# Latents and output stage of an MLA layer: transposes on TensorE, one PSUM set for the output projection

**Trace summary.** One profiled execution on the slowest core, in us unless ns is written; L12 is line 12 of the kernel. 1 busy time (PEld: TensorE's weight loads), 2 busy tenths in 40 slices (PEclk: granted clock), 3 DMA queues, 4 the chain that ended last, 5 costly groups with the idle time before them and its releaser, 6 DMA issues.

```text
span 3309.0 us, 42022 instructions; the slowest of 8 cores (3267.4 to 3309.0 us)
## 1 busy us (share of the span) xinstructions
PE 2921.1 (88%) x15746; PEld 1370.8 (41%) x15746; DVE 1146.2 (35%) x1679; ACT 1199.9 (36%) x1336; POOL 257.2 (8%) x302
## 2 busy tenths in 40 slices
PE   1797988889784978599999979999999999999999
PEld 0343444445342433243444434444444444444444
DVE  2554777777562332234444423222100000000010
ACT  0334666666562222165555547555300000000000
POOL 0002222122210000000000000111100000000110
PEclk9778999999897987699999999999999999999999
DMA  9995999999999888999989998888632222222442
GB/s 198 250 219 99 179 174 182 179 173 179 186 164 169 223 236 222 243 293 291 291 280 290 293 219 287 279 279 276 228 102 76 76 76 76 77 77 76 127 143 86
DMA packets 520774, 626.54 MB, mean 189 GB/s; under 512 B 415856, under 2 KB 415856, under 8 KB 496768
## 3 DMA queue, kind: packets, MB, share of 16 engines
q1 hardware_dynamic: 504512, 570.04, 65.0%
q0 software_dynamic: 16064, 53.82, 7.4%
HBM read 440.01 MB, written 102.76 MB: 164 GB/s over the span
## 4 chain that ended last, share of the span: by engine, by line
PE 40%; DMA 11%; issue 3%; ACT 2%; DVE 1%; SPq 1%; POOL 0%; ACTq 0%; DVEq 0%; POOLq 0%
PE ps L1231 22%; PE ps L1253 18%; DMA stg<-w_p 11%; ACT Bs L1134 2%; DVE gpart L1171 1%; SPq L1051 0%; SPq L1064 0%; ACT wq L1130 0%; DVE wq L1153 0%; POOL y L1107 0%; ACT L1130 0%; DVE BB L1164 0%; DVEq L1152 0%; ACTq L1124 0%; SPq L1057 0%
## 5 line engine op out<-in xcount | busy, mean ns | idle before, releaser
L1231 PE MATMUL ps<-BB,wq 128*128 128x512 bf16 x5632 | 1236.2, 383 | 58.0 <-DVE wq L1153 58.0
L1231 PEld LDWEIGHTS ps<-BB,wq 128*128 128x128 bf16 x5632 | 553.6, 99 | 740.2 <-issue 91.9
L1253 PE MATMUL ps<-wq,h_sb 128*128 128x512 bf16 x2816 | 608.1, 379 | 0.0
L1253 PEld LDWEIGHTS ps<-wq,h_sb 128*128 128x128 bf16 x2816 | 275.5, 98 | 332.2
L1130 ACT ACTIVATE wq<-stg,tcol 128x2048 bf16<-128x2048 f32 x132 | 264.2, 2001 | 389.5 <-DMA stg<-w_p 259.0
L1153 DVE TENSOR_TENSOR wq<-wq,Bs 128x2048 bf16<-128x2048 bf16 x132 | 161.8, 1226 | 632.7 <-ACT Bs L1134 632.7
L673 ACT ACTIVATE gb<-gb 128x1024 f32<-128x1024 f32 x178 | 189.1, 1062 | 335.7 <-DMA gb<-w_p 333.7
L658 PE MATMUL ps<-wo,ot 128*128 128x512 bf16 x1024 | 261.6, 425 | 51.4 <-DMA ot<-BB 50.5
L1119 ACT ACTIVATE dump<-ps 128x1024 f32<-128x1024 f32 x88 | 89.2, 1014 | 595.5 <-PE ps L1231 595.5
L1147 DVE TENSOR_TENSOR h_sb<-dump,ps 128x1024 bf16<-128x1024 f32 x88 | 107.1, 1217 | 557.9 <-PE ps L1231 557.9
L1134 ACT ACTIVATE Bs<-stg,tcol 128x2048 bf16<-128x2048 f32 x132 | 262.2, 1987 | 0.0
(11 more groups left out here) (81 smaller groups left out, 2047.1 us busy)
## 6 DMA issues: line engine op xcount, KB each, us to landing
gb<-w_p SPq DMA_DIRECT2D x264, 512.0 KB, 6.1
stg<-w_p SPq DMA_DIRECT2D x132, 1024.0 KB, 11.0
w1qT<-wq SPq DMA_DIRECT2D x44, 512.0 KB, 9.1
w2qT<-wq SPq DMA_DIRECT2D x44, 512.0 KB, 9.8
w3qT<-wq SPq DMA_DIRECT2D x44, 512.0 KB, 9.2
wq<-w1qT SPq DMA_DIRECT2D x44, 512.0 KB, 3.3
wq<-w2qT SPq DMA_DIRECT2D x44, 512.0 KB, 3.3
wq<-w3qT SPq DMA_DIRECT2D x44, 512.0 KB, 3.4
```

Source lines behind the costliest of these rows:

```text
L1231: ins = e.matmul(px(m, c)[:, hf * 512:(hf + 1) * 512] .rearrange("p (a b) -> p a b", b=128), w[:, kc * 128:(kc + 1) * 128], BT[:, t0 // 12 ...
L1253: ins = e.matmul(pu(tl), h_sb[:, c * FT + tl * 128: c * FT + (tl + 1) * 128], w[:, ci * 512:(ci + 1) * 512], start=(c == 0), stop=(c == HC ...
```

**Starting point.**

| | before |
|---|---|
| time, median of 3 runs (lowest to highest) | 3301.01 us (3292.03 to 3402.42) |
| profiled execution, own time | 3310.53 us |
| its span on the slowest core (of 3267.4 to 3309.0) | 3309.0 us |
| TensorE busy | 2921.1 us, 88% |
| VectorE, ScalarE busy | 1146.2 us, 1199.9 us |
| DMA bytes, mean rate | 626.54 MB, 189 GB/s |
| chunk sums on ScalarE, `gb` activations (L673) | 178, 1062 ns each |
| output projection's matmuls (L658) | 1024, from 1060.6 to 1376.4 us |

**Reference program.**

```python
# per core: x [2048, 2048] f32; layernorm has no gain; 16 heads, 128 plain + 64 rotary dims
n = layernorm(x)
kv = rmsnorm(n @ w_dkv, g_kv);  k_rope = rope(n @ w_ukrope)
q = rmsnorm(n @ w_dq, g_q) @ w_uq          # split into q_nope, rope(q_rope)
k_nope, v = kv @ w_uknope, kv @ w_uv
attn = softmax(causal((q_nope k_nope^T + q_rope k_rope^T) / sqrt(192)))
x = x + concat_heads(attn @ v) @ w_o       # the output projection
# then the feed-forward: _quantize(w) needs gamma = mean(abs(w)) of each whole matrix first
m = layernorm(x)
x = x + (sigmoid(m @ q(w1).T) * (m @ q(w2).T)) @ q(w3).T
```

**Modification.** TensorE transposes the normalised tile, the head outputs and the second layernorm's result, 16 blocks of 128x128 each, into PSUM; ScalarE and VectorE copy one half each to SBUF. The DMA transposes of these three are gone (those of `L` and of the attention's `PT` stay). In the latents, no chunk is summed; the output stage has 15 times 6 chunks. The rotary tables are loaded at the third tile, and the first head's weights after the first tile's matmuls. The first two tiles' matmuls are interleaved by quarters of `wlat`. The output projection has one set of four PSUM banks, and the other four take transposes. The blocks of `w_o` are loaded one per attention step. The order of the slots for the next head's q and k is q, q, q, q, k, k, k, k.

```diff
-ABS_LAT = 2
-ABS_OUT = 4
+ABS_OUT = 6
...
-    for t in range(NT):
-        lat[t] = list(range(c, c + ABS_LAT))
-        c += ABS_LAT
...
-    for n in range(14):
+    for n in range(15):
         out[n] = list(range(c, c + ABS_OUT))
...
-    return ("q" if i % 2 == 0 else "k", h + 1, i // 2)
+    return ("q" if i < 4 else "k", h + 1, i % 4)
...
             for t in range(NT):
-                e.wait_ge(s_nm, t + 1)
-                if t >= 3:
-                    e.wait_ge(s_lat, t - 2)
-                e.dma_start_transpose(
-                    xT[t % 3][:, :].rearrange("p (a b) -> p a b", b=128),
-                    lt[t % 2][:, :]).then_inc(s_xT[t % 3], 16)
                 if t + 3 < NT:
                     xload(t + 3)
+                if t == 2:
+                    e.dma_start(cos_sb[:, :], qc_hbm.ap()).then_inc(s_cs, 16)
+                    e.dma_start(sin_sb[:, :], qs_hbm.ap()).then_inc(s_cs, 16)
...
-                e.wait_ge(s_on, n + 1)
-                e.dma_start_transpose(
-                    BB[:, t * 2048:(t + 1) * 2048]
-                    .rearrange("p (a b) -> p a b", b=128),
-                    lo[n % 2][:, :]).then_inc(s_bb[n % 2], 16)
...
+            def xtrans(t):
+                e.wait_ge(s_nm, t + 1)
+                for hf in range(2):
...
+                    pb = ps[:, PP + 512 * hf:PP + 512 * hf + 512].bitcast(BF16)
+                    for k in range(8):
+                        kc = 8 * hf + k
+                        ins = e.transpose(
+                            pb[:, k * 128:(k + 1) * 128],
+                            lt[t % 2][:, kc * 128:(kc + 1) * 128],
+                            idn_sb[:, :])
+                    ins.then_inc(s_xp, 1)
...
+            xtrans(0)
+            xtrans(1)
+            e.wait_ge(s_xa, 2)
+            e.wait_ge(s_xv, 2)
+            for q in range(4):
+                e.wait_ge(s_wl[q], 16)
+                for t in range(2):
+                    latents(t, 4 * q, 4 * q + 4)
+            xtrans(2)
+            for t in range(2, NT):
+                if t + 1 < NT:
+                    xtrans(t + 1)
+                e.wait_ge(s_xa, t + 1)
+                e.wait_ge(s_xv, t + 1)
+                e.wait_ge(s_tok, t - 1)
+                latents(t, 0, KC)
...
                 for q in range(4):
-                    if n >= 2:
-                        e.wait_ge(s_ad, 4 * (n - 2) + q + 1)
+                    if n >= 1:
+                        e.wait_ge(s_ad, 4 * (n - 1) + q + 1)
                     for kc in range(KC):
                         ins = e.matmul(
-                            ps[:, o0 + q * 512:o0 + (q + 1) * 512],
+                            ps[:, q * 512:(q + 1) * 512],
                             ot[n % 3][:, kc * 128:(kc + 1) * 128],
                             wo[kc][:, q * 512:(q + 1) * 512],
                             start=(kc == 0), stop=(kc == KC - 1))
                     ins.then_inc(s_wp, 1)
+                    if q == 0 and 1 <= n and n + 1 < NT:
...
+                        for hf in range(2):
+                            half_transpose(BB, TILES[n + 1] * 2048, hf,
+                                           4 + hf).then_inc(s_tt, 1)
+                    if q == 2 and n >= 1:
+                        ln_transpose(n - 1)
...
             for n in range(NT):
+                chunks = OUT_ABS.get(n, [])
+                if 1 <= n and n + 1 < NT:
+                    e.wait_ge(s_tt, 4 + 2 * n)
+                    e.activation(ot[(n + 1) % 3][:, 1024:2048],
+                                 ps[:, 5 * 512:6 * 512].bitcast(BF16), AF.Copy
+                                 ).then_inc(s_ta, 1)
+                for c in chunks[:3]:
+                    absum(c)
+                if n >= 1:
+                    ln_evac(n - 1)
+                for c in chunks[3:]:
+                    absum(c)
                 e.wait_ge(s_ob, n + 1)
                 c = 60 + 2 * (n % 2)
                 e.activation(stat[:, 64 + n % 2:65 + n % 2],
                              stat[:, c + 1:c + 2], AF.Sqrt,
                              bias=cst[:, 0:1]).then_inc(s_os, 1)
-                for c in OUT_ABS.get(n, []):
-                    absum(c)
+            ln_evac(NT - 1)
```

More of the change, by code:

```diff
@@ L37, in _chunk_schedule @@
     lat, att, out = {}, {}, {}
-    for t in range(NT):
-        lat[t] = list(range(c, c + ABS_LAT))
-        c += ABS_LAT
     for s in range(NS):
-        h, i = divmod(s, 8)
-        if h < 15 and i in (1, 2, 3, 5, 6, 7):
+        if s < 120 and s % 8 not in (0, 4):
             att[s] = [c]
             c += 1
-    for n in range(14):
+    for n in range(15):
         out[n] = list(range(c, c + ABS_OUT))
@@ L241, in build @@
     s_x = [sem(f"x{i}") for i in range(3)]
-    s_xT = [sem(f"xT{i}") for i in range(3)]
+    s_xp, s_xa, s_xv = sem("xp"), sem("xT_act"), sem("xT_dve")
     s_L = [sem(f"L{i}") for i in range(4)]
@@ L261, in build @@
     s_xo = [sem(f"xo{i}") for i in range(4)]
-    s_ot = [sem(f"ot{i}") for i in range(3)]
+    s_tt, s_ta, s_tv = sem("ot_pe"), sem("ot_act"), sem("ot_dve")
     s_wp, s_ad, s_ob = sem("wp"), sem("ad"), sem("ob")
@@ L265, in build @@
     s_xw = [sem(f"xw{i}") for i in range(4)]
-    s_bb = [sem(f"bb{i}") for i in range(2)]
+    s_lt, s_la, s_lv = sem("ln_pe"), sem("ln_act"), sem("ln_dve")
     def chunk_src(c):
@@ L299, in _ @@
                 xload(t)
[L300 to L303, removed]
             for t in range(NT):
-                e.wait_ge(s_nm, t + 1)
-                if t >= 3:
-                    e.wait_ge(s_lat, t - 2)
-                e.dma_start_transpose(
-                    xT[t % 3][:, :].rearrange("p (a b) -> p a b", b=128),
-                    lt[t % 2][:, :]).then_inc(s_xT[t % 3], 16)
                 if t + 3 < NT:
                     xload(t + 3)
+                if t == 2:
+                    e.dma_start(cos_sb[:, :], qc_hbm.ap()).then_inc(s_cs, 16)
+                    e.dma_start(sin_sb[:, :], qs_hbm.ap()).then_inc(s_cs, 16)
                 if t >= 2:
                     ltrans(t - 2)
-                if t + 1 < NT:
-                    for c in LAT_ABS[t + 1]:
-                        gload(c)
             ltrans(NT - 2)
@@ L322, in _ @@
                 gload(c)
[L324 to L328, removed]
-                e.dma_start_transpose(
-                    ot[n % 3][:, :].rearrange("p (a b) -> p a b", b=128),
-                    BB[:, t * 2048:(t + 1) * 2048]
-                ).then_inc(s_ot[n % 3], 16)
             def xoload(n):
@@ L355, in _ @@
                     xoload(1)
[L356 to L360, removed]
             xoload(2)
@@ L365, in _ @@
                 gload(c)
-            out_c = [c for n in range(14) for c in OUT_ABS[n]][2:]
+            out_c = [c for n in range(15) for c in OUT_ABS[n]][2:]
             for n in range(NT):
-                if n + 3 < NT:
-                    otrans(n + 3)
-                for c in out_c[4 * n:4 * n + 4]:
+                t = TILES[n]
+                for c in out_c[ABS_OUT * n:ABS_OUT * n + ABS_OUT]:
                     gload(c)
-                t = TILES[n]
                 e.wait_ge(s_ad, 4 * (n + 1))
@@ L377, in _ @@
                     xoload(n + 3)
-                e.wait_ge(s_on, n + 1)
-                e.dma_start_transpose(
-                    BB[:, t * 2048:(t + 1) * 2048]
-                    .rearrange("p (a b) -> p a b", b=128),
-                    lo[n % 2][:, :]).then_inc(s_bb[n % 2], 16)
             for i in range(4):
                 e.wait_ge(s_xw[i], 64)
-            for i in range(2):
-                e.wait_ge(s_bb[i], 128)
         @blk.gpsimd
@@ L401, in whload @@
                             ).then_inc(s_wh[h % 2], 16)
+            e.wait_ge(s_lat, 1)
             wrload(0)
@@ L460, in _ @@
                         qassemble(h + 1)
-                elif h == 12:
+                if h >= 12 and h + 1 < H:
+                    qassemble(h + 1)
+                if h == 12:
                     e.wait_ge(s_ed, SD[("r", 3, 7)])
-                    woload(0)
-                    woload(1)
+                    for k in (0, 1):
+                        e.wait_ge(s_sC, 8 * h + 4 + 3 * k)
+                        woload(k)
                 elif h == 13:
-                    woload(2)
-                    woload(3)
+                    for k in (2, 3):
+                        e.wait_ge(s_sC, 8 * h + 4 + 3 * (k - 2))
+                        woload(k)
                 elif h == 14:
                     e.wait_ge(s_qr, 48)
[L470 to L476, removed]
+                    for k in (4, 5, 6, 7):
+                        e.wait_ge(s_sC, 8 * h + 2 * k - 6)
+                        if k == 6:
+                            e.wait_ge(s_sa, SA[("q", 15, 3)])
+                        woload(k)
+            for k in range(8, KC):
+                e.wait_ge(s_sC, 120 + k - 8)
+                if k == 10:
+                    e.wait_ge(s_sa, SA[("k", 15, 3)])
```

(135 more changed lines are left out.)

**Forecast.** The prediction took DMA engines to bound the latents and, in the output stage, the wait for transposed heads with a chunk and root loop behind it; 40 + 10 + 10 = 60 us saved gave 3240 us, range 3195 to 3290.

**After the run.** Run time went up by 1.1%.

The changed kernel is slower: 3331.8, 3338.39 and 3328.15 us against 3301.01 and 3292.03 us before, a ratio of 1.011 with a 95% interval of 1.006 to 1.016. The profiled execution took 3331.8 us; its slowest core spans 3330.1 us (before 3309.0).

The account below looks back on a forecast made before the run.

Parts of the forecast that it names:

- 40 us in the latents: Latents: with a start near 45 us and 10.5 us a tile, the stage ends about 40 us earlier.
- 10 in the output stage: Output stage: 19 to 20 us a tile expected against 22.7 us, the stage gaining only about 10 us.
- 10 in the tail: Tail, TensorE busy 22.77 of 50 us: without the last DMA transpose it shortens by about 10 us.
- the price of a chunk: Output stage: two more chunks a tile, counted within some 5 MB of plain traffic at 230 to 290 GB/s.
- the loop: Output stage, behind TensorE's wait for transposed heads: ScalarE waits 178 us for chunks, VectorE 158 us for ScalarE's root.
- The way to slower that the prediction named: Output stage: if 5.7 us a chunk holds, six take 34 us, 15 tiles 510, ending near 3470 us; no separate chance.
- The transposes on TensorE: Output stage: 32 added TensorE transposes a tile, an estimated 3 us, with two evacuations.
- The start: Latents: TensorE's first tile starts near 45 us instead of 72.2 us.
- a shorter tile: Latents: a tile takes 10.5 us instead of 11.5 us.
- A tile's matmuls: Latents: a tile's 48 matmuls cost about 9 us, from 32.90 us for 175; 16 transposes add an estimated 1.5 us.
- the DMA engines pace the latents: Latents: DMA engines set the pace, at a share of 1.02; TensorE idles 86.5 us for the transposed tile.

**Why the prediction was wrong.**

The prediction gave 3240 us, 60 us faster, with a range of 3195 to 3290; the kernel is 1.1% slower, at 3331.8 us. It held a change within 2% for likeliest (0.52), and that came about, but on the other side of zero: luck, not the mechanism. The sum had three terms: 40 us in the latents, 10 in the output stage and 10 in the tail.

**The output stage was the wrong term.** It was forecast to shorten by about 10 us, at 19 to 20 us a tile; it grew from 313.9 to 375.3 us, 23.5 us a tile. The main cause is the move of chunk sums into it, six a tile instead of four, through two buffers: with the old distribution put back alone, in a version in which the remaining DMA transposes are plain copies, the stage took 278.3 us instead of 377.8 us, and the whole kernel 76.7 us less. With no chunks in the stage at all it took 250.5 us. The step that failed is the price of a chunk. The prediction had seen the loop (ScalarE waiting 178 us for chunks, VectorE 158 us for ScalarE's root), but weighed the two DMA transposes a tile that go away against the work that is added, and priced the new chunks by bytes, 5 MB a tile at 230 to 290 GB/s. The bytes did not bind: after the change the DMA share in this stage is 0.71 to 0.74. What binds is that a load may start only when the sum two chunks back is done, in a queue that also holds a store and a load of 1 MB a tile. That gave 4.09 us a chunk on the slowest core (66 sums in 270 us), and six are 24.5 us. With four buffers and the same 90 chunks the stage took 295.4 us, 18.5 us a tile, and only then were the DMA engines nearly full, at 278 to 280 GB/s. The price by bytes was thus about right for a deeper ring and wrong for this one. Taken off the changed kernel's 3331.8 us, the 76.7 us would leave about 3255 us, inside the range; that is an estimate from two versions with plain copies, and no run shows it.

**The way to slower that the prediction named had the right place but not the right price.** It kept 5.7 us a chunk, 34 us a tile and an end near 3470 us. But 5.7 us is the tile's 22.7 us over its four chunks, whatever filled that tile. One tile of SyncE's issues before the change (core 0; start us, us to the last issue) shows what did:

```profile
1265.39 7.76 SPq L286 DMA_DIRECT2D gb<-w_p  x4
...
1274.19 10.95 SPq L379 DMA_TRANSPOSE BB<-lo  x1
```

The four loads held the queue for 7.8 us and the transpose of `lo` for 11 us. SyncE stood waiting for the chunk sums for 63.3 of 227 us there, and for 287.9 of 370 us after the change: the ring was not the main limit before and became it. In the changed queue a chunk took 4.09 us. No price of the ring itself was worked out. Two loads in flight give one (5.5 us to landing after the change, plus 1.25 us for the sum, over two): 3.4 us, or 20 us a tile, an estimate; the third load of a tile, which in the round followed took 11.9 us behind the store and the load of 1 MB, comes on top of that. The chance of slower by over 2% stood at 0.06.

**The transposes on TensorE did what was forecast.** They were priced at about 3 us a tile; 16 blocks took 1.06 us at full clock and 1.87 us behind a wait. With no chunks in the stage at all, TensorE ran without a gap at 15.7 us a tile, 250.5 us in all. The single PSUM set cost nothing that shows. These parts together gain time: with the old distribution of chunks the stage took 278.3 us, against 313.9 us before.

**The latents gained 28.7 us instead of 40.** The start was right (45 us forecast, 43.4 measured). About 16 us of the gain come from the chunks, since with the 32 sums back in the latents, in the version with plain copies, the first matmul came at 59.1 us instead of 42.7. The forecast of a shorter tile, 10.5 us for 11.5, failed: from first to last matmul the stage took 174.0 us before and 174.1 us after. A tile's matmuls, 9 us in the sum, had been read from the slowest core at a granted clock of 0.73; at 1.00 they take 7.7 us (below). The prediction said that the DMA engines pace the latents, but of the 86.5 us for which TensorE waited for the transposed tile, 72.2 were the start, and only 14.3 us were waits between tiles. On core 2, where the two traces can be laid beside each other, they are 15.5 us (88.5 less 73.0), and 13.2 of them lie in the first seven tiles. Later TensorE ran one tile after another at full clock, with a single wait of 1.1 us in four tiles, though the DMA share was above 1:

```profile
161.40:192.30 30.90, 29.61 (x192) 14.51 (x195) 22.80 (x50) 11.88 (x31) 0.00 (x0) 1.00 1.09 272
```

(kernel before, core 2, the four tiles between two groups: 7.7 us each; busy us of PE, PEld, DVE, ACT, POOL, clock, DMA share, GB/s.) After the change the four tiles there take 34.6 us, 8.7 us each, since each also has 16 transposes, about 1 us, on TensorE:

```profile
131.90:166.50 34.60, 33.77 (x244) 17.53 (x242) 24.24 (x53) 9.17 (x23) 0.00 (x0) 0.96 0.45 117
```

Fourteen tiles of such transposes lie behind the first matmul, and their some 14 us give back most of what the 14 to 16 us of waits had cost. Besides, the first two tiles take longer: on core 2 the third tile's matmuls start 29.8 us after the first's (21.6 us before), with a wait of 3.3 us for a quarter of `wlat` and one of 5.9 us for the third normalised tile. A DMA share near 1.0 beside a TensorE that runs almost without gaps did not mean that the DMA engines set the pace.

**The tail was right in kind and a little larger:** 10 us forecast, 14.1 us measured from the last matmul with `w_o` to the first of the feed-forward.

Measured, the terms are 28.7 and 14.1 us gained, about 10 us in attention and the feed-forward (3.3 and 6.6, the latter from two cores alone), and 61.4 us lost. The loss in the output stage turns the sign. How the small parts (the order of the q and k slots, one block of `w_o` per step, the later table loads) act alone was not measured; together with all else, attention changed by 3.3 us.

**What to carry to other kernels.**

When work moves from one stage to another, price it by the ring that feeds it in its new place: buffers, time of a load to land, time of the use, and what else stands in the same queue. A byte count gives only the pace that a deep enough ring would reach; look at whether the DMA share is near 1.0 before using it. And when a profile shows a wait, take the start of the stage off first: what is left is all that can be gained between its tiles, and the work that replaces the wait must be charged against it.

**What the runs showed of the hardware.**

With the DMA transposes that the change keeps (the attention weights' and those into `L`) replaced by plain copies of the same bytes, attention fell from 766.6 to 701.4 us on the mean of eight cores. Between 500 and 800 us, on core 2 of both, the DMA share fell from 0.95 to 0.58 while the rate rose from 176 to 188 GB/s. The issues of that stretch (engine, kind, count, KB, median us to landing) were, after the change and in the run with plain copies:

```profile
PT<-P SPq DMA_TRANSPOSE x53, 5.7
```

```profile
PT<-P SPq DMA_DIRECT2D x55, 544.0 KB, 3.3
```

The Trainium skill, "Advanced Engine Details and Errata", section "X-Bar Transpose (TRN2)", says that transposing DMAs are as fast as regular ones. Here they are not, and the measurement decides: the same bytes took 5.7 us to land with the transpose and 3.3 us without, and the transposes filled the DMA engines (0.95) where the copies left 0.42 of them free.

TensorE's transposes of the same shape had two prices in one stage. Those of `BB`, issued right behind matmuls, took 219 ns each by the record and 1.06 us for 16; those of `lo`, issued after a wait of 5 to 15 us, 309 ns and 1.87 us. In the timeline of after:

```profile
1213.00 1.86 PE L596 MATMUL ps<-idn_sb,lo 128*128 128x128 bf16 x16 [10.11 <-DVE lo L1050]
1214.66 8.12 PE L686 MATMUL ps<-wo,ot 128*128 128x512 bf16 x32
1222.61 1.06 PE L596 MATMUL ps<-idn_sb,BB 128*128 128x128 bf16 x16
1223.51 7.07 PE L686 MATMUL ps<-wo,ot 128*128 128x512 bf16 x32
```

The 32 matmuls after the wait also took 8.12 us instead of 7.07. The granted clock of the two sets of transposes (length, busy us of PE, PEld, DVE, ACT, POOL, clock, DMA share, GB/s):

```profile
1213.00:1214.80 1.80, 1.80 (x17) 1.80 (x18) 1.80 (x4) 0.00 (x0) 0.00 (x0) 0.50 0.79 278
...
1222.60:1223.60 1.00, 1.00 (x18) 0.98 (x17) 0.35 (x2) 0.00 (x0) 0.00 (x0) 1.00 0.88 246
```

Behind the wait of 10.11 us TensorE ran at 1.2 GHz, and it was back at 2.4 GHz before the next transposes. Over the stage the granted clock is 0.83 to 0.86, while without chunks in the stage, where TensorE had no gap, it was 1.00 (1003 to 1069 us of that run). So such a wait costs TensorE about 2 us more than its own length here (0.8 us in the transposes and 1.05 in the matmuls behind them).
